# Four attentions rewritten: two float32r parts for three bfloat16 parts, and pipelines over steps of four heads

## What was changed

The one function becomes two, `self_attention` and `cross_attention`. Queries and keys are cut into two float32r parts (ScalarE writes the high part, VectorE the low one; GpSimd has none left to make) and stacked as three products in 96 rows, with the maxima in two rows more. With D=32 a score is therefore one matmul over 98 rows where it was two over 128 rows. With D=8 in c0 the maxima go over 3 chunks of 512 keys and one of 66 for four heads at once; in c1 over four chunks of 402. The maxima of a step are made a step ahead (two steps ahead for a few of them, and in the self-attentions), so that the rows of maxima stand behind tile 10 of the step before. The weights of the output are normalised on GpSimd, and the output of a batch is made during the next batch. In c1 GpSimd sums 9 tiles of exponentials instead of 8. In a1 the mask is one GpSimd operation for four heads. Weighing, exponentials and the projections stay in float32.

```diff
-def attention(nc, r, name, w, *, D, cross, mask, kv_src, resid, dest):
-        PR, STACKS, MAX_ROW = D, 2, 2 * D
-        places = [(0, PR * i, jq, jk) for i, (jq, jk) in enumerate(((0, 0), (0, 1), (1, 0), (1, 1)))]
-        places += [(1, PR * i, jq, jk) for i, (jq, jk) in enumerate(((0, 2), (2, 0)))]
-        QP = sb("QP", [P, GU, 3, T], BF16)
-        KP = sb("KP", [P, GU, 3, nk], BF16)
...
+def self_attention(nc, r, name, w, *, D, kv_src, resid, dest):
+    products = ((0, 0), (1, 0), (0, 1))
...
+                def mask(at, kt):
...
+                    nc.gpsimd.tensor_tensor(EM[:, kt, :, :], E[:, (at.k * KT + kt) % ER, :, kt * P:kt * P + P],
+                                            later[:, :, :], ALU.mult).then_inc(masked, 1)
...
+                def exps(s, k):
+                    act.wait_ge(pv, s + 1)
+                    for kt in range(KT):
+                        act.wait_ge(scored, KT * s + kt + 1)
+                        c0 = kt * P if small else 0
+                        nc.scalar.activation(E[:, (k * KT + kt) % ER, :, c0:T], psS[:, kt, :, c0:T],
+                                             ACT.Exp, scale=scale).then_inc(exped, 1)
...
+                def step(t, k, last, value_jobs):
+                    at = At(t, k, last)
+                    if at.next_step:
+                        rows = maxima_rows(at.s + 1)
...
+                    if small:
+                        weigh_upto_own(at, 0)
+                        score_maxima(at.ahead(2), some)
+                        weigh_upto_own(at, 1)
+                    else:
+                        tile_sums(at, 0)
+                        score_maxima(at.ahead(2), some[0:2])
+                        tile_sums(at, 1)
+                        score_maxima(at.ahead(2), some[2:4])
...
+                    if not small:
+                        weigh_later(at)
+                    if at.next_step:
+                        for job in rows:
+                            pe.wait_ge(free[job[0]], emptied(job))
+                        score(at.s + 1, at.ahead(1))
...
+def cross_attention(nc, r, name, w, *, D, kv_src, resid, dest):
+    products = ((0, 0), (1, 0), (0, 1))
...
+    chunks = cuts(S, BANK)
+    REST = 66
+    if small:
+        max_jobs = [(qt, (hh,), c) for c in range(3) for qt in range(QT) for hh in range(HG)]
+        max_jobs += [(qt, tuple(range(HG)), 3) for qt in range(QT)]
+    else:
+        max_jobs = [(qt, (hh,), c) for c in range(4) for qt in range(QT) for hh in range(HG)]
...
+    MW = -(-S // 4) + -(-S // 4) % 2
+    max_cols = [(chunks[c][0], BANK) if c < 3 else (S - REST, REST) for c in range(4)] if small else \
+        [(min(c * MW, S - MW), MW) for c in range(4)]
+    NM = len(max_jobs)
...
+    def maxima_of(at, q):
+        if q < MAX_SLOTS:
+            n = NM - EARLY
+            return 1, range(EARLY + n * q // MAX_SLOTS, EARLY + n * (q + 1) // MAX_SLOTS) if at.next_step else range(0)
+        n, q = KT - MAX_SLOTS, q - MAX_SLOTS
+        return 2, range(EARLY * q // n, EARLY * (q + 1) // n) if at.after_next else range(0)
...
+        QP = sb("QP", [P, 2, T], F32R)
+        KP = sb("KP", [P, 2, S], F32R)
+        QS = sb("QS", [P, QR, GQ, HG, T], F32R)
+        KS = sb("KS", [P, 2, HG, S], F32R)
...
+                def score_maxima(g, slot_k, slot_q, some):
+                    for qt, heads, c in some:
+                        slot = take()
+                        a, n = max_cols[c]
+                        for j, hh in enumerate(heads):
+                            ins = mm(psA[:, slot, j * n:j * n + n],
+                                     QS[0:MAX_AT, slot_q, g if small else 0, hh, qt * P:qt * P + P],
+                                     KS[0:MAX_AT, slot_k, g if small else hh, a:a + n], start=True, stop=True)
+                        ins.then_inc(full[slot], 1)
...
+                def score(s, k, slot_k, slot_q, kt):
+                    a, n = kts[kt]
+                    pe.wait_ge(exped, KT * s + kt + 1)
+                    out = psS[0:n, (k * KT + kt) % SR, :, :]
+                    if small:
+                        for h0 in range(0, HG, 2):
+                            ins = mm(out[:, h0:h0 + 2, :], KS[0:MAX_AT + 2, slot_k, k % NG, a:a + n],
+                                     QS[0:MAX_AT + 2, slot_q, k % NG, h0:h0 + 2, :], start=True, stop=True)
+                    else:
+                        for hh in range(HG):
+                            ins = mm(out[:, hh, :], KS[0:MAX_AT + 2, slot_k, hh, a:a + n],
+                                     QS[0:MAX_AT + 2, slot_q, 0, hh, :], start=True, stop=True)
+                    ins.then_inc(scored, 1)
...
+                def step(t, k, last):
+                    at = At(t, k, last)
+                    for q in range(KT):
+                        if q == ROWS_AT and at.next_step:
+                            rows = maxima_rows(at.s + 1)
+                        if q in PAIRS:
+                            for kt in (q + 1, q + 2):
+                                score(at.s, k, *at.unit(0)[0:2], kt)
+                        elif q < KT - 1 and q - 1 not in PAIRS:
+                            score(at.s, k, *at.unit(0)[0:2], q + 1)
+                        elif q == KT - 1 and at.next_step:
+                            for job in rows:
+                                pe.wait_ge(free[job[0]], emptied(job))
+                            score(at.s + 1, k + 1, *at.unit(1)[0:2], 0)
+                        if q - 1 not in PAIRS:
+                            maxima(at, q)
...
+                        if pooled and q not in pooled and q > 0:
+                            tile_sums(at, k, q)
...
+                        weigh(at, k, q)
+                        if q - 1 in PAIRS:
+                            maxima(at, q)
...
```

More of the change, by code:

```diff
@@ L18 @@
 BF16 = mybir.dt.bfloat16
+F32R = mybir.dt.float32r
 ACT = mybir.ActivationFunctionType
@@ L101, in take, with latest @@
         return self.job(self.n - jobs)
+    def latest(self, n):
+        return [self.job(self.n - n + k) for k in range(n)]
     def last(self):
-        return [self.job(self.n - 2), self.job(self.n - 1)]
+        return self.latest(2)
     def done(self):
@@ new lines, in self_attention @@
+    LAST = TB * NG
+    VC = D + NG if small else 32
+    GU = 1 if small else NG
+    VW = GU * P
+    products = ((0, 0), (1, 0), (0, 1))
+    MAX_AT = 96
+    max_jobs = [(0, (0, 1, 2, 3)), (1, (0, 1)), (1, (2, 3))] if small else [(qt, hh) for qt in range(QT) for hh in ((0, 1), (2, 3))]
+    NM = len(max_jobs)
+    ROW_JOBS = 2
+    UQ = 1 if small else 2
+    VJ = 1 if small else KT
+    QUERIES_AT, KEYS_AT, VALUES_AT, OUT_AT = 0, 1, 2, 3
+    jobs_of_turn = LAST * (NM + ROW_JOBS) + TB * (2 * UQ + VJ + 1)
@@ L225, in attention @@
+    SLOTS = 3
+    PAD = -jobs_of_turn % SLOTS
     ER = 4
     SR = 2
[L227 to L251, removed]
+    SUMS = NG - 1 if small else NG
+    class At:
+        def __init__(self, t, k, last):
+            self.t, self.k, self.last = t, k, last
+            self.s, self.b, self.g = t * LAST + k, t * TB + k // NG, k % NG
+            self.par = k // NG % 2
+            self.next_step = not (last and k >= LAST - 1)
+            self.after_next = not (last and k >= LAST - 2)
+            self.projects = not (last and k // NG + 2 >= TB)
+            self.values = self.g == VALUES_AT and not (last and k // NG + 1 >= TB)
+            self.queries = self.g == QUERIES_AT and self.projects
+            self.keys = self.g == KEYS_AT and self.projects
+            self.stacks = self.g == VALUES_AT and self.projects
+            self.source = self.g == OUT_AT and not (last and k // NG + 3 >= TB)
+            self.after_batch = k >= NG
+            self.out = self.g == OUT_AT and self.after_batch
+        def ahead(self, n):
+            k = self.k + n
+            return k % NG, k // NG % 2, self.t * (TB // 2) + k // NG // 2
@@ L276, in attention @@
[L276 to L283, removed]
+        bias = sb("bias", [P, 2 + NG]) if small else None
@@ new lines, in self_attention @@
+        xq = sb("xq", [C, 2, T])
+        xk = xq if small else sb("xk", [C, 2, T])
+        QP = sb("QP", [P, GU, 2, T], F32R)
+        KP = sb("KP", [P, GU, 2, T], F32R)
+        QS = sb("QS", [P, 2, H, T], F32R)
+        KS = sb("KS", [P, 2, NG if small else H, T], F32R)
+        if small:
+            V = [buf[:, :, :].rearrange("p t c -> p (t c)") for buf in (r.A, r.XO)]
+        else:
+            v_all = sb("V", [P, 2, KT * H * VC])
+            V = [v_all[:, slot, :] for slot in range(2)]
@@ L289, in attention @@
[L289 to L292, removed]
+        Y = sb("Y", [P, 2, NG if small else NG + 1, T])
+        den = sb("den", [P, T])
@@ L313, in attention @@
         exped = sem("exp_done")
-        masked = sem("exp_masked")
+        masked = None if small else sem("exp_masked")
         pv = sem("pv_done")
-        added = sem("exp_added")
-        sums_used = sem("sums_used")
```

(274 more changed lines are left out.)

1515 lines of the change are left out of this document (995 added, 520 removed).

## What the kernel has to compute

```python
# layer 0: 16 heads of D=8, causal; then 16 heads of D=8 over the context
att = jnp.where(causal, einsum('bhqd,bhkd->bhqk', q, k) * scale, -jnp.inf)
y = einsum('bhqk,bhkd->bhqd', softmax(att), v)
y = y + einsum('bhqk,bhkd->bhqd', softmax(einsum('bhqd,bhkd->bhqk', qc, kc) * scale), vc)
x = x + y.reshape(...) @ Wp + bp
# layer 1: 16 heads of D=32; a1 keeps only later keys AFTER the softmax, a2 is over the context
a = softmax(einsum('bhsd,bhtd->bhst', q, k) * D ** -0.5)
a = a * mask                      # a1 only: t > s
o = einsum('bhst,bhtd->bhsd', a, v).reshape(...)
x_out = x + o @ li1_w + li1_b     # then gelu feed-forward
```

## Baseline

| what | value |
|---|---|
| time, median of 3 runs | 7640.23 us (7640.15 to 7645.39) |
| span of the profiled execution | 7674.8 us |
| busy: TensorE, VectorE, ScalarE, GpSimd | 74%, 58%, 36%, 28% |
| maxima (VectorE reduces, both cross-attentions) | 4096 of 571 ns, 2203.8 us busy |
| exponentials of both cross-attentions | 1664 of 1024 ns, 1700.3 us busy |
| sums of exponentials on GpSimd (c1) | 384 of 2357 ns, 905.0 us busy |
| masking on GpSimd (a1) | 512 of 456 ns, 215.7 us busy |

### One profiled run, no edit

One profiled execution on the slowest core, in us unless ns is written; L12 is line 12 of the kernel. 1 busy time (PEld: TensorE's weight loads), 2 busy tenths in 40 slices (PEclk: granted clock), 3 DMA queues, 4 the chain that ended last, 5 costly groups with the idle time before them and its releaser, 6 DMA issues. The chain is left out here.

```text
span 7674.8 us, 125496 instructions
## 1 busy us (share of the span) xinstructions
PE 5695.3 (74%) x43545; PEld 3023.5 (39%) x43545; DVE 4429.8 (58%) x9512; ACT 2725.7 (36%) x3492; POOL 2168.4 (28%) x2287
## 2 busy tenths in 40 slices
PE   5776599989989651565665588988888998888731
PEld 3554233333333331343443244444444444444411
DVE  4555577877778455344443555555555565555348
ACT  1222255555555321222223243443444444343310
POOL 1000000000000122333331355555554555555200
PEclk8777799999999765788788799999999999999865
DMA  1110332333323021433330344444444444444000
GB/s 35 27 31 19 51 47 39 43 50 48 48 30 48 3 47 36 91 74 74 74 74 4 83 107 100 92 106 101 92 105 95 100 96 104 102 92 104 7 0 11
DMA packets 366089, 478.13 MB, mean 62 GB/s; under 512 B 65483, under 2 KB 289494, under 8 KB 355414
## 3 DMA queue, kind: packets, MB, share of 16 engines
q1 hardware_dynamic: 364374, 465.36, 29.9%
q10 hardware_dynamic: 1280, 6.56, 0.3%
HBM read 317.61 MB, written 154.21 MB: 61 GB/s over the span
## 5 line engine op out<-in xcount | busy, mean ns | idle before, releaser
L928 DVE TENSOR_REDUCE c_maxima<-c_psA 128x1 f32<-128x401 f32 (+1 forms) x4096 | 2203.8, 571 | 686.3 <-PE c_psA L696 646.7
L589 ACT ACTIVATE YT<-c_psS 128x1024 f32<-128x1024 f32 (+1 forms) x1664 | 1700.3, 1024 | 1982.7 <-PE c_psS L741 1279.2
L696 PE MATMUL c_psA<-c_KS,c_QS 96*128 96x401 bf16 (+3 forms) x4096 | 1309.5, 349 | 71.2 <-DMA c_QS<-c_q_parts 35.6
L768 PE MATMUL c_psO<-YT,c_V 128*32 128x256 f32 x13312 | 1115.9, 400 | 1.6 <-ACT YT L589 1.3
L739 PE MATMUL c_psS<-c_QS,c_KS 128*128 128x256 bf16 (+1 forms) x3328 | 860.2, 289 | 149.1 <-DMA c_QS<-c_q_parts 115.3
L514 POOL TENSOR_TENSOR c_sums<-c_sums,YT 128x1024 f32<-128x1024 f32 x384 | 905.0, 2357 | 31.7
L741 PE MATMUL c_psS<-c_QS,c_KS 128*128 128x256 bf16 (+1 forms) x3328 | 858.4, 289 | 0.0
L696 PEld LDWEIGHTS c_psA<-c_KS,c_QS 96*128 96x128 bf16 (+1 forms) x4096 | 402.7, 98 | 981.8 <-issue 451.6
L733 PE MATMUL c_psS<-c_QS,c_KS 98*128 98x512 bf16 (+1 forms) x1664 | 534.3, 396 | 68.8 <-DVE c_QS L943 50.7
L928 DVE TENSOR_REDUCE a_maxima<-a_psA 128x2 f32<-128x512 f32 (+1 forms) x512 | 304.6, 622 | 454.5 <-PE a_psA L702 362.2
L768 PEld LDWEIGHTS c_psO<-YT,c_V 128*32 128x32 f32 x13312 | 315.9, 110 | 452.1 <-issue 404.3
(11 more groups left out here) (287 smaller groups left out, 7653.1 us busy)
## 6 DMA issues: line engine op xcount, KB each, us to landing
c_KS<-c_k_parts SPq DMA_DIRECT2D x480, 400.2 KB, 7.6
c_k_parts<-c_KP SPq DMA_DIRECT2D x80, 1200.8 KB, 4.7
a_KS<-a_k_parts SPq DMA_DIRECT2D x96, 256.0 KB, 8.2
a_QS<-a_q_parts SPq DMA_DIRECT2D x96, 256.0 KB, 8.4
c_QS<-c_q_parts SPq DMA_DIRECT2D x384, 64.0 KB, 7.7
c_q_parts<-c_QP SPq DMA_DIRECT2D x80, 192.0 KB, 1.9
a_q_parts<-a_QP SPq DMA_DIRECT2D x16, 768.0 KB
a_k_parts<-a_KP SPq DMA_DIRECT2D x16, 768.0 KB
```

Of the source, the lines that this page charges most:

```text
L589: nc.scalar.activation(E[0:n, (g * KT + kt) % ER, :, c0:T], psS[0:n, (g * KT + kt) % SR, :, c0:T], ACT.Exp, scale=scale).then_inc(exped, 1)
L696: ins = mm(psA[:, slot, 0:n], QS[rows, 0, *q_rows(g, hh, sl), qt * P:qt * P + P], KS[rows, 0, *k_rows(g, hh, sl), a:a + n], start=True, st ...
L768: ins = mm(psO[rows, c0:T], v, e[:, hh, c0:T], start=kt == 0, stop=kt == KT - 1)
L928: nc.vector.tensor_reduce(dst, src, AX.X, ALU.max).then_inc(free[slot], 1)
```

## A guess before measuring

Waits in TensorE's order set the steps before, VectorE would be the floor after. Gains of 64 x (13.9 + 3.7 + 4.5 + 6.8) = 1,850 us from 7,640 leave 5,790, stated as 5,780 us; range 5,400 to 6,200.

## On the chip

Change in run time: -21.1%.

The changed kernel takes 6,026.95 us (median of 4 runs, 6,022.2 to 6,032.98) against 7,642.81 for the kernel before in the same measurement: a ratio of 0.789, 95% interval 0.7878 to 0.7901. That is 1,616 us less.

What follows compares the result with a forecast made beforehand.

Steps and rivals of the forecast that it cites:

- the order on TensorE: In the four attentions: no engine fills the steps, TensorE's order carries waits; the change takes the maxima rows off the path.
- Fewer scores: In c1: the change halves the scores; with the maxima rows off the path, a step goes from 43.9 to 30 us.
- The steps of the self-attentions: In a0 and a1: only two exponentials, mask, weighing and copy are left, 6 us a step in a0, 7.5 in a1.
- VectorE keeps almost all its work, so it becomes the floor: 25 us in c1, 20 in c0: In the cross-attentions: VectorE bounds a step; with good but imperfect overlap c1 takes 30 us, c0 23.
- The rate of float32r: In TensorE's matmuls: about bfloat16's 0.32 us per 512 columns, with somewhat dearer weight loads; the main uncertainty.
- the way to lose: In c0 and c1: float32r runs like float32, steps about 58 and 63 us, kernel near 10,100 us; slower 0.06.

## Review

### Why the prediction was right, and where it missed

The prediction was 5,780 us, range 5,400 to 6,200, faster with a chance of 0.93. Measured were 6,027 us. Below a0 and a1 are the self-attentions, c0 and c1 the cross-attentions, and each has 64 steps.

**Main cause: the order on TensorE.** The prediction held that no engine filled the steps before and that TensorE's fixed order carried waits, which pipelining would remove. That is shown: with late maxima, that is with all maxima made only one step ahead, their rows at the end of the step and no work added, the kernel took 389 us more (both cross-attentions, where the next step's first scores also went behind the last weighing) and 521 us more (both self-attentions, measured once). Together that is 910 us beside the gain of 1,616, and it holds what the order costs in clock. a0 with late maxima took 627 us against 642 before and 341 after, so undoing the order takes back nearly all of its gain. The 910 us are not an exact share: the late orders are those of the changed kernel and not a copy of the old one, and c0 with late maxima took 1,808 us, more than its 1,692 before.

**Fewer scores.** The prediction had the scores of c1 halved. Making each score matmul of c1 twice cost 290 us (measured once). In c1, the stage with the largest gain (720 us), the halved scores thus weigh more than the order, which was worth 153 us there. With both late orders, and the scores of c1 and a1 made twice, in one kernel, 1,154 us came back.

**The steps of the self-attentions.** Forecast were 6 us in a0 and 7.5 in a1, measured 5.3 and 7.5. That the numbers are so near is in part luck. The forecast took them from a chain of two exponentials, mask, weighing and copy, but TensorE was busy 94% of a window in a0 (100 to 300 us) and in a1 (2,650 to 2,850), so its own work fills most of the step. It also left out the clock: the granted clock rose from 0.72 and 0.83 to 0.99 and 0.97. The Trainium skill, "TensorE: Matmul & The Clock Gate", section "HAM oscillation — how this bites in real kernels", describes a kernel whose TensorE waits between bursts of matmuls, so that each burst begins at the slow clock; there the wait is for a transfer, here for the maxima. The trace agrees: with late maxima the clock of a1 was 0.73.

**The step that failed: "VectorE keeps almost all its work, so it becomes the floor: 25 us in c1, 20 in c0".** With every maximum in the cross-attentions taken over half the columns the kernel fell by only 132 us, while VectorE's busy share in c1 fell from 66 to 46%. VectorE's own time had fallen too, to 21.8 us a step in c1 (66% of 32.8) and 19.0 in c0 (78% of 24.4). TensorE sets most of the pace instead: it was 95% busy in c1 and 96% in c0, and of the 6.1 us that second scores add to a step of c1, 4.6 showed in the time. For c0 this rests on the busy share alone. I had summed VectorE's time per step and not TensorE's. So c1 took 32.8 us a step where I said 30, c0 24.4 where I said 23, and the two gained 850 us where I had forecast 1,126. The self-attentions gained 770 where I had forecast 723, mostly from the quicker step of a0; I had read their paces before from one window each, 10.5 and 14.3 us, where the whole stages give 10.0 and 14.9, and these two errors nearly cancel. 276 us too little, 47 too much, and 10 us that I rounded off the time make 239 of the miss of 247 us.

**The rate of float32r.** I assumed bfloat16's rate with somewhat dearer weight loads, and the way to lose was float32's. The assumption on the rate held: 512 columns took 409 ns on average against 397, one record each; 256 columns follow each other at 0.117 us. "Somewhat dearer" was too little for the weight load, which took 190 ns against 104. The Trainium skill, "TensorE: Matmul & The Clock Gate", section "Weight-path perf modes — Fast Weight Load (FWL) and DoubleRow", says that the fast weight load isn't used for FP32 operands; the trace, which names these operands f32, agrees with its 190 ns.

**What stays open.** Some 460 us, mainly in a1 and c1, were read from the traces and not run. In a1 before, TensorE waited 144.6 us for stacks landing from DRAM, 15 times; in c1 115.3. After, such waits are gone in a1 and 5.6 us in c1. That would be about half. TensorE also has less to do in c1 beside the scores: the sums of exponentials had it busy for 286 us before and 204 after, as GpSimd sums one tile more, and the projections of keys and values, whose matmuls now go over 64 rows and not 128, for 404 and 339. How much of this reached the end, and how much the single mask operation, keys without a pass through DRAM, and normalising on GpSimd carry, was not tried.

### What to carry to other kernels

Where no engine is full, look at the engine whose order is fixed and find the chain that it waits for once a step (here matmul, maximum, transpose, placing, matmul); starting that chain one step earlier takes no instruction less, and undoing it cost 910 us beside a gain of 1,616. Sum every engine's time per step before naming the next floor, TensorE's by start-to-start times and not by busy means (0.117 us against 0.288 for the same 256 columns). And count a wait of TensorE at more than its length where the granted clock falls behind it: it fell to 0.73 in a1 with late maxima, and in c1 it stayed at 0.97 or above.

### What the hardware showed that was not expected

More TensorE work made a stage shorter. With late maxima a1 took 731 us. With late maxima and each of its 512 score matmuls made twice it took 674, at a clock of 0.91 instead of 0.73 (that kernel also had late maxima and second scores in other stages). Window in a1 of that kernel:

```profile
3300.00:3700.00 400.00, 317.85 (x2993) 233.54 (x2992) 186.27 (x380) 147.91 (x200) 143.51 (x145) 0.91 0.54 121
```

It holds 2,993 matmuls in 400 us where the kernel without the second scores has 2,420, in the same busy time (318 and 319 us). Each stage time is from one profile.
